# A state-space layer with a feed-forward layer on eight cores: the units of TensorE and ScalarE placed from slot tables, and the convolution's old columns written ahead of the copy

### Which function is being tuned?

```python
def _L0_attn_ref(x, W_in, conv_w, conv_b, W_x, w_dt, b_dt, A_log, D_param, W_out):
    xz = jnp.einsum('bld,ed->ble', x, W_in)
    xc, z = jnp.split(xz, 2, axis=-1)
    xc = xc.transpose(0, 2, 1)
    xc = jax.lax.conv_general_dilated(xc, conv_w, window_strides=(1,), padding=[(d_conv - 1, 0)], ..., feature_group_count=d_inner)
    xc = xc + conv_b[None, :, None]
    xc = jax.nn.silu(xc.transpose(0, 2, 1))
    xp = jnp.einsum('bld,ed->ble', xc, W_x)
    delta = jax.nn.softplus(xp[..., -1:] * w_dt + b_dt)
    B_in = xp[..., :d_state]
    C = xp[..., d_state:2 * d_state]
    A = -jnp.exp(A_log)
    dA = jnp.exp(delta[..., None] * A)
    dBx = (delta * xc)[..., None] * B_in[:, :, None, :]
    # scan over l: h = dA_t * h + dBx_t ; y_t = einsum('bdn,bn->bd', h, C_t)
    y = ys.transpose(1, 0, 2) + D_param * xc
    y = y * jax.nn.silu(z)
    return jnp.einsum('ble,de->bld', y, W_out)

def _L0_ffn_ref(x, W1, b1, W2, b2, scale):
    lt = jax.lax.dynamic_slice_in_dim(x, LORA_TOKEN_INDEX, LORA_DIM, axis=1)
    even, odd = lt[:, ::2, :], lt[:, 1::2, :]
    m1 = (even[:, :4, :, None] * odd[:, :4, None, :]).reshape(Bx, Hx, Dx)
    m2 = (even[:, 4:, :, None] * odd[:, 4:, None, :]).reshape(Bx, Dx, Hx)
    h = jnp.einsum('bsd,hd->bsh', x, W1) + scale * jnp.einsum('bsd,bhd->bsh', x, m1) + b1
    h = jax.nn.gelu(h, approximate=False)
    return jnp.einsum('bsh,oh->bso', h, W2) + scale * jnp.einsum('bsh,boh->bso', h, m2) + b2

x = _layernorm(x + _L0_attn_ref(x, ...))      # x: 16 x 2048 x 1024, d_inner 2048, 16 states
x = _layernorm(x + _L0_ffn_ref(x, ...))       # hidden 4096
```

### What does the change do?

- `x_slots`, `post_slots` and `post_items` with their regular spacing give way to four tables of text, one for TensorE and one for ScalarE, each for the first chunk and for the others. A bar ends a slot; a token is a unit (X1.2 is the projection of tile 2 of the next chunk, O, F and D are output projection, feed-forward up and down of the chunk before, E and L the two steps of delta, V the transposed tile). ScalarE does its units in the order written, no longer sorted by kind within a slot. The units behind the last scan keep their order.
- A unit of TensorE may be given a bank that ScalarE empties up to two slots later in its own order. GELUs are placed one unit at a time instead of in pairs.
- The three old columns ahead of a convolution tile are written by GpSimd before ScalarE's copy of the tile (`before_cols`), and kept for the next chunk afterwards (`keep_cols`); the convolution waits for both directly.
- The decays have 12 tiles instead of 10, and ScalarE makes them 4 slots ahead instead of 3. The diagonal matrices of the first chunks lie in the space of `hh`.

```diff
--- before.py
+++ after.py
@@ -38,8 +38,9 @@
 NXC = 20
 NY = 20
 NZ = 3
-NDA = 10
+NDA = 12
 NHM = 3
+LEAD = 4
 
 
 C_ALOG, C_WDT, C_BDT, C_CB, C_CWD, C_B1, C_SCL, C_EPS, C_M1, C_M2, N_PRM = \
...
+PE_MAIN = """
+X1.0 | X2.0 X1.1 | | P X2.1 | V.1 Z.1 | O.0.0.0 | O.0.0.1 O.0.1.0 | | O.0.1.1 O.0.2.0 | | X1.2 O.0.2.1 |
+O.0.3.0 | X2.2 O.0.3.1 | O.1.0.0 | X1.3 | V.2 O.1.0.1 | S.0.1 | O.1.1.0 | Z.2 | Z.3 | X2.3 O.1.1.1 V.3 |
+O.1.2.0 | X1.4 | O.1.2.1 | O.1.3.0 | O.1.3.1 | LA U.0 | X1.5 | V.4 F.0.0 | LB F.0.1 | S.1.1 X2.4 | X2.5 |
+Z.4 F.0.2 | | F.0.3 F.0.4 | | F.0.5 X1.6 V.5 | F.0.6 | | F.0.7 | | X1.7 | F.0.8 F.0.9 | | Z.5 |
+F.0.10 F.0.11 | V.6 X2.6 | Z.6 X2.7 | F.0.12 | F.0.13 | X1.8 | F.0.14 | T.0.0 | F.0.15 | V.7 | X1.9 T.0.1 |
+D.0.0.0 D.0.0.1 | | D.0.0.2 | D.0.0.3 X2.8 | Z.7 X1.10 | V.8 | Z.8 X2.9 | | D.0.1.0 | D.0.1.1 D.0.1.2 |
+D.0.1.3 | | X1.11 D.0.2.0 | D.0.2.1 V.9 | D.0.2.2 | D.0.2.3 | Z.9 | D.0.3.0 | D.0.3.1 X2.10 | | X2.11 |
+Z.10 D.0.3.2 | D.0.3.3 V.10 | | X1.12 U.1 | F.1.0 | X1.13 F.1.1 | | S.0.2 V.11 F.1.2 | F.1.3 | X2.12 |
+Z.11 X2.13 | F.1.4 | F.1.5 | F.1.6 | F.1.7 | | X1.14 V.12 F.1.8 | | F.1.9 | X1.15 | F.1.10 | F.1.11 F.1.12 |
+| Z.12 F.1.13 | | X2.14 V.13 | X2.15 Z.13 | T.1.0 | | F.1.14 F.1.15 | | D.1.0.0 D.1.0.1 T.1.1 |
+V.14 D.1.0.2 | | D.1.0.3 | D.1.1.0 | D.1.1.1 | D.1.1.2 | PB | V.15 | PC Z.14 Z.15 | D.1.1.3 | | D.1.2.0 |
+D.1.2.1 D.1.2.2 | D.1.2.3 | | D.1.3.0 D.1.3.1 V.16 | D.1.3.2 | D.1.3.3 | | | | Z.16 |
+"""
+ACT_MAIN = """
+X1.0 | E.1 | L.1 X2.0 X1.1 | V.1 P | | X2.1 Z.1 | | | | | O.0.0 | O.0.1 X1.2 O.0.2 E.2 | L.2 QP | O.0.3 | | |
+YP X1.3 V.2 E.3 | L.3 | O.1.0 X2.2 | S.0.1 | Z.2 Z.3 X2.3 | | Q.0.1 V.3 O.1.1 | X1.4 | | O.1.2 |
+O.1.3 LA E.4 | L.4 U.0 | | X1.5 V.4 E.5 | L.5 LB | F.0.0 F.0.1 S.1.1 | X2.4 X2.5 Z.4 | | | |
+F.0.2 F.0.3 F.0.4 F.0.5 | V.5 X1.6 | E.6 | L.6 | | | F.0.6 F.0.7 X1.7 | Q.1.1 | F.0.8 F.0.9 |
+Z.5 F.0.10 F.0.11 V.6 Z.6 X2.6 X2.7 | | F.0.12 F.0.13 | X1.8 | | | E.7 | L.7 F.0.14 V.7 F.0.15 | | | | | | |
+T.0 E.8 | L.8 X1.9 X2.8 Z.7 X1.10 D.0.0 E.9 | L.9 V.8 X2.9 | | | | D.0.1 | | X1.11 | Z.8 V.9 | D.0.2 | | |
+E.10 | L.10 | | X2.10 Z.9 | X2.11 Z.10 | | V.10 | | D.0.3 | U.1 E.11 | L.11 X1.12 X1.13 | F.1.0 F.1.1 |
+S.0.2 | Q.0.2 | V.11 F.1.2 F.1.3 X2.12 Z.11 X2.13 E.12 | L.12 | F.1.4 F.1.5 | | | F.1.6 X1.14 F.1.7 | V.12 |
+| | F.1.8 Y.0 F.1.9 | X1.15 E.13 | L.13 | F.1.10 F.1.11 | | | F.1.12 F.1.13 Z.12 V.13 X2.14 X2.15 Z.13 E.14 |
+L.14 | | | F.1.14 F.1.15 | | | T.1 | E.15 | L.15 V.14 | | | | D.1.0 | PB V.15 B | PC N | Z.14 | | | | |
+E.16 | L.16 | Z.15 D.1.1 | V.16 | | D.1.2 | D.1.3 | | Z.16 |
+"""
+
+
+def item_of(token, p):
+
+    name, *n = token.split(".")
+    n = [int(x) for x in n]
+    g = p * NDT + n[0] if n else 0
+    if name in ("X1", "X2", "PB", "PC", "B", "N"):
+        kind = {"PB": "PR2", "PC": "PR3", "B": "BNC", "N": "DTREP"}.get(name, name)
+        return (kind, p + 1, *n) if p + 1 < NC else None
+    if name in ("Z", "V", "E", "L"):
+        return ({"V": "VT", "E": "DEL", "L": "LN"}.get(name, name), g) if g < G else None
+    c = p - 1
+    if name in ("P", "QP", "YP"):
+        return ({"P": "ST", "QP": "RSTD", "YP": "STORE"}[name], c - 1, 1, 2)[:4 if name != "YP" else 3] if c > 0 else None
+    if c < 0 or name in ("LA", "LB") and c % CPS:
+        return None
+    if name in ("LA", "LB"):
+        return "LR" + name[1], c // CPS
+    if (name, len(n)) in (("O", 2), ("D", 2), ("T", 1)):
+        n.append({"O": 1, "D": 3, "T": 1}[name])
+    return ({"O": "OUT", "F": "F1", "D": "F2", "S": "ST", "U": "UT", "T": "T2", "Q": "RSTD", "Y": "STORE"}[name], c, *n)
+
+
+def lay(text, p, at):
+
+    s = p * CS
+    for token in text.split():
+        if token == "|":
+            s += 1
+            continue
+        it = item_of(token, p)
+        if it is not None:
+            at[s].append(it)
...
+    for p in range(NC):
+        lay(PE_MAIN if p else PE_FIRST, p, pe)
+        lay(ACT_MAIN if p else ACT_FIRST, p, act)
...
+    for s in sorted(act):
+        for it in act[s]:
+            kind = it[0]
+            if kind == "X1":
+                pool[s - 1].append(("PRE",) + it[1:])
+                if it[1] % CPS < CPS - 1:
+                    pool[s].append(("SAVE",) + it[1:])
+                if it[1] <= 1:
+                    pool[s - 1].append(("CD",) + it[1:])
+            elif kind in ("OUT", "F2"):
+                pool[s + 1].append(("RB",) + it[:4])
...
     for s in act:
-        for it in act[s]:
-            emptied[bank_key(it)] = s
-            if it[0] == "F1":
-                emptied[("F1", it[1], it[2], it[3] - 1)] = s
+        for i, it in enumerate(act[s]):
+            emptied[bank_key(it)] = (s, i)
             if it[0] == "LRA":
-                emptied[("LRA2", it[1])] = s
-    until = [-10 ** 9] * 3
+                emptied[("LRA2", it[1])] = (s, i)
+    until = [(-10 ** 9, 0)] * 3
     count = [0] * 3
     of = {}
     for s in sorted(pe):
@@ -235,7 +287,7 @@
                 if key in of:
                     continue
                 j = min(range(3), key=lambda k: until[k])
-                assert until[j] <= s, (it, s, until)
+                assert until[j][0] <= s + 2, (it, s, until)
                 of[key] = (j, count[j])
                 count[j] += 1
                 until[j] = emptied[key]
...
-    cdiag = [nc.alloc_sbuf_tensor(f"cdiag{j}", [P, 4 * P], BF16) for j in range(2)]
-    ddiag = [nc.alloc_sbuf_tensor(f"ddiag{j}", [P, P], BF16) for j in range(2)]
...
+    cdiag = [hh[:, j * 4 * P:(j + 1) * 4 * P] for j in range(2)]
+    ddiag = [hh[:, (8 + j) * P:(9 + j) * P] for j in range(2)]
...
-            t.wait_ge(s_halo, n + 1)
+            t.wait_ge(s_pre, n + 1)
+            t.wait_ge(*emptied(("X1", c, j)))
...
         def xpre_copy(it):
             n = it[1] * NDT + it[2]
             ps = bank(it)
-            if n >= 2:
-                s_.wait_ge(s_halo, n - 1)
+            c2, j2 = divmod(n - 2, NDT)
+            if n >= 2 and c2 % CPS < CPS - 1:
+                s_.wait_ge(s_save, n_save(c2, j2))
...
-            for v in (u - 1, u):
-                ps = bank(("F1", c, h, v))
-                for e in range(2):
-                    m = 2 * v + e
-                    i = s_.activation(hh[:, m * TH:(m + 1) * TH], ps[:, e * TH:(e + 1) * TH], AF.Gelu,
-                                      bias=prm[:, C_B1 + m:C_B1 + m + 1])
-                i.then_inc(free(("F1", c, h, v)), 1)
+            ps = bank(it)
+            if (c, h, u) == (0, 0, 0):
+                s_.wait_ge(s_yq, 4 * (NDT - 1) + 1)
+            for e in range(2):
+                m = 2 * u + e
+                i = s_.activation(hh[:, m * TH:(m + 1) * TH], ps[:, e * TH:(e + 1) * TH], AF.Gelu,
+                                  bias=prm[:, C_B1 + m:C_B1 + m + 1])
+            i.then_inc(free(it), 1)
...
-            for it in its:
-                if it[0] == "X2":
+                elif kind == "X2":
                     xc_silu(it)
-                elif it[0] == "Z":
+                elif kind == "Z":
                     z_silu(it)
-            for it in its:
-                if it[0] == "F1":
+                elif kind == "F1":
                     gelu(it)
-            for it in its:
-                if it[0] == "DEL":
+                elif kind == "DEL":
                     delta_exp(it[1])
-                elif it[0] == "BNC":
+                elif kind == "LN":
+                    delta_ln(it[1])
+                elif kind == "RSTD":
+                    rstd_of(it)
+                elif kind == "BNC":
                     c_store(it[1])
-                elif it[0] == "DTREP":
+                elif kind == "DTREP":
                     dt_spread(it[1])
-                elif it[0] == "STORE":
+                elif kind == "STORE":
                     store(it)
-            if 0 <= s + 3 < G * NP:
-                decays(s + 3)
-            for it in its:
-                if it[0] == "DEL":
-                    delta_ln(it[1])
-                elif it[0] == "RSTD":
-                    rstd_of(it)
+            if 0 <= s + LEAD < G * NP:
+                decays(s + LEAD)
...
-        def halo_cols(it):
+        def before_cols(it):
+
+            _, c, j = it
+            n = c * NDT + j
+            if n >= 2:
+                bank, k = bank_of[("X2",) + divmod(n - 2, NDT)]
+                p.wait_ge(s_full[bank], k + 1)
+            if c % CPS == 0:
+                p.memset(xpre[n % 2][:, 0:4], 0.0).then_inc(s_pre, 1)
+            else:
+                p.wait_ge(s_save, n_save(c - 1, j))
+                p.tensor_copy(xpre[n % 2][:, 1:4],
+                              halo[(c - 1) % 2][:, j * 4:j * 4 + 3]).then_inc(s_pre, 1)
+
+        def keep_cols(it):
 
             _, c, j = it
             n = c * NDT + j
             p.wait_ge(*emptied(("X1", c, j)))
-            if c % CPS < CPS - 1:
-                p.tensor_copy(halo[c % 2][:, j * 4:j * 4 + 3], xpre[n % 2][:, T + 1:T + 4])
-            if c % CPS == 0:
```

(103 more changed lines are left out.)

### Where does the old version spend its time?

The page is one execution under the profiler, slowest core; times in us unless marked ns, Lnnn a source line. Parts: engine busy times, 40 slices in busy tenths (PEclk is TensorE's granted clock), DMA queues, the critical chain, the costliest instruction groups (busy, mean ns, idle before and its releaser), DMA issues.

```text
span 3665.8 us, 72241 instructions; the slowest of 8 cores (3642.7 to 3665.8 us)
## 1 busy us (share of the span) xinstructions
PE 3125.9 (85%) x21688; PEld 2065.9 (56%) x21688; DVE 3074.1 (84%) x2688; ACT 2816.3 (77%) x4264; POOL 940.2 (26%) x1331
## 2 busy tenths in 40 slices
PE   6666578988989889989889889899889888788897
PEld 2333245656656556666566556666556565565676
DVE  0999978889989899999989899898999899898600
ACT  4777667887888968888888978978788877878332
POOL 6222313022421133120431234211430224101132
PEclk9888789999999999999999999999999999998998
DMA  7468788546545465446545465455544444443576
GB/s 117 70 95 104 119 168 169 144 140 157 157 125 143 131 159 150 135 130 170 151 134 145 128 165 148 119 148 147 165 139 143 138 133 137 117 123 111 158 226 181
DMA packets 300965, 517.04 MB, mean 141 GB/s; under 512 B 45784, under 2 KB 97368, under 8 KB 299104
## 3 DMA queue, kind: packets, MB, share of 16 engines
q1 hardware_dynamic: 268544, 421.07, 40.3%
q0 software_dynamic: 13984, 72.32, 12.8%
q10 hardware_dynamic: 18064, 19.02, 1.9%
HBM read 550.90 MB, written 57.29 MB: 166 GB/s over the span
## 4 chain that ended last, share of the span: by engine, by line
PE 42%; DVE 19%; ACT 19%; issue 16%; DMA 2%; POOL 1%; DVEq 1%; ACTq 1%; SPq 0%; POOLq 0%
DVE hq L1014 13%; PE ps_f L710 7%; PE ps_f L674 7%; ACT da L859 7%; PE ps_dbx L528 6%; PE ps_f L560 6%; PE ps_y L548 5%; DVE hm L1024 5%; ACT L859 3%; ACT hh L919 2%; PE ps_f L616 2%; ACT L919 1%; DMA wr<-w_scr 1%; PE ps_f L575 1%; ACT L792 1%
## 5 line engine op out<-in xcount | busy, mean ns | idle before, releaser
L1014 DVE TENSOR_TENSOR_SCAN hq<-da,state,ps_dbx 128x512 bf16<-128x512 f16 x1536 | 1855.1, 1262 | 244.4 <-PE ps_dbx L528 209.4
L859 ACT ACTIVATE da<-delta,prm_sb 128x512 f16<-128x512 f32 x2048 | 1349.7, 713 | 135.8 <-DVE hq L1014 124.4
L528 PE MATMUL ps_dbx<-dp,vt 128*128 128x256 bf16 x4096 | 639.3, 281 | 261.8 <-DVE hq L1014 257.0
L1014 DVE TENSOR_TENSOR_SCAN hq<-da,ps_dbx 128x512 bf16<-128x512 f16 x512 | 585.0, 1197 | 131.6 <-PE ps_dbx L528 130.9
L528 PEld LDWEIGHTS ps_dbx<-dp,vt 128*128 128x128 bf16 x4096 | 378.0, 100 | 493.4 <-issue 403.0
L1024 DVE TENSOR_TENSOR hm<-hq,crep 128x2048 bf16<-128x2048 bf16 x512 | 641.5, 1253 | 0.2 <-DVE hq L1014 0.2
L548 PE MATMUL ps_y<-hm,cst_sb 128*128 128x512 bf16 x2048 | 562.4, 400 | 2.9 <-DVE hm L1024 2.9
L674 PE MATMUL ps_f<-y,wr 128*128 128x256 bf16 x4096 | 500.3, 277 | 67.8 <-ACT hh L919 25.6
L1147 POOL CAST state<-hq 128x4 f32<-128x4 bf16 x384 | 71.7, 187 | 1805.6 <-DVE hm L1024 1805.6
L560 PE MATMUL ps_f<-xT,wr 128*128 128x512 bf16 x2048 | 498.7, 388 | 42.0 <-DMA wr<-wts 16.5
L674 PEld LDWEIGHTS ps_f<-y,wr 128*128 128x128 bf16 x4096 | 398.6, 99 | 171.3 <-issue 97.8
(11 more groups left out here) (92 smaller groups left out, 2549.5 us busy)
## 6 DMA issues: line engine op xcount, KB each, us to landing
wr<-w_scr SPq DMA_DIRECT2D x1487, 256.0 KB, 3.0
w_scr<-wts POOLq DMA_DIRECT2D x30, 1024.0 KB, 12.8
crep<-c_scr POOLq DMA_DIRECT2D x32, 512.0 KB, 4.1
outT<-rr ACTq DMA_DIRECT2D x16, 1024.0 KB, 5.7
wr<-wts POOLq DMA_DIRECT2D x49, 256.0 KB, 5.4
wr<-w_scr SPq DMA_DIRECT2D x96, 128.0 KB, 2.5
xt_scr<-xt POOLq DMA_DIRECT2D x8, 1024.0 KB, 12.8
wr<-xt_scr SPq DMA_DIRECT2D x64, 128.0 KB, 3.3
```

The lines of the kernel that those rows point to most:

```text
L528: i = t.matmul(ps_dbx[s % 2][:, tb * 256:(tb + 1) * 256], vt[g % 2][:, tb * P:(tb + 1) * P], dp[:, k * 1024 + tb * 256:k * 1024 + (tb + 1) ...
L859: s_.activation(da[:, (e % NDA) * T:(e % NDA + 1) * T], delta[g % 2][:], AF.Exp, scale=a_col(dt, 2 * k + n)).then_inc(s_da, 1)
L1014: v.tensor_tensor_scan(hq[:, at:at + T], da[:, (e % NDA) * T:(e % NDA + 1) * T], ps_dbx[s % 2][:, n:2 * T:2], first, OP.mult, OP.add).then ...
```

### How long did it take before?

| | |
|---|---|
| time, median of 3 runs | 3662.59 us (3660.92 to 3675.15) |
| span of the profiled execution, slowest of 8 cores | 3665.8 us (cores: 3642.7 to 3665.8) |
| TensorE busy | 3125.9 us, 85% |
| VectorE busy | 3074.1 us, 84% |
| ScalarE busy | 2816.3 us, 77% |
| GpSimd busy | 940.2 us, 26% |
| chain that ended last | PE 42%, DVE 19%, ACT 19%, issue 16% |

### What was predicted before the run?

The prediction took VectorE and TensorE, in lockstep and each waiting for the other, to bound the body. From 3662.6 us it took 95 for products and 20 for decays, together 115, giving 3548 us, 8 times in 10 between 3430 and 3670.

### What happened to the run time?

Faster: a run takes 2.8% less time than it did.

The changed kernel takes 3562.2 us (median of 4 runs; the kernel before beside it 3668.9 us), a ratio of 0.9718 with a 95% interval of 0.969 to 0.9746: 2.8% faster, about 103 us. The span of the profiled execution fell from 3665.8 to 3553.9 us.

The account below looks back on a forecast made before the run.

Parts of the forecast that it names:

- evener slots of TensorE: In the body: evening the slots' load takes somewhat over a third of VectorE's 256.7 us of waits for TensorE's products, 95 us.
- mostly off the path: ScalarE, seven chunks: 28 returns and as many loads out go, 56 x 1.283 = 72 us, mostly not shortening the run.
- More tiles and a longer lead: Two more decay tiles and a lead of 4 slots take 20 of VectorE's 32.4 us of waits for ScalarE's decays.
- The column copies: GpSimd's copies leave the chain to convolution: at most 40.6 us of TensorE's waits, counted within the products' waits, not added.
- The start and the tail stay: The start, a wait of 83.7 us, and the tail behind the last scan, 200 us without VectorE, remain.
- TensorE may stand on full banks: Opposite case: TensorE's waits for ScalarE grow by 80 us, time about 3740 us; slower by over 0.5% was given 0.17.

### Why was the prediction right in its number and wrong in its cause?

**The main cause.** The gain hangs on ScalarE's table loads: they cost the new order far less time than the old one. It was forecast from an evener load of TensorE, which by itself shows no gain. With SiLU and GELU replaced by the identity, which leaves one table load, the old order took 3463.7 us and the new one 3488.5 us: in the seven chunks behind the first the two are level, 2790 against 2786 us on one core, where with the loads the new order was 131 us ahead (2982 against 2851). Put the other way, the loads cost the old order 5.3% or 194 us, for 521 loads, and the new one 1.9% or 69 us, for 443. Those 125 us, less the 22 us by which the new order is slower without loads, are the 103 us measured. The smaller number of loads is not the whole of it: with 84 loads added to the changed kernel, so that it had more than the kernel before (527 against 521), it took 59 us more and was still 44 us faster than the kernel before.

How a load gets to the end of the kernel is seen in the timeline of the kernel before, core 6; the brackets give the idle time ahead of an instruction and what ended it:

```profile
624.24 1.91 PE L674 MATMUL ps_f<-y,wr 128*128 128x256 bf16 x16
...
625.30 2.56 ACT L859 ACTIVATE da<-delta,prm_sb 128x512 f16<-128x512 f32 x4
...
627.88 1.28 ACT L919 ACT_TABLE_LOAD   x1
629.18 1.57 ACT L919 ACTIVATE hh<-ps_f,prm_sb 128x256 bf16<-128x256 f32 x4
630.76 1.28 ACT L859 ACT_TABLE_LOAD   x1
630.97 3.12 PEld L674 LDWEIGHTS ps_f<-y,wr 128*128 128x128 bf16 x16 [3.69 <-issue]
631.00 3.57 PE L674 MATMUL ps_f<-y,wr 128*128 128x256 bf16 x16 [3.54 <-ACT hh L919]
...
634.36 1.06 PE L528 MATMUL ps_dbx<-dp,vt 128*128 128x256 bf16 x4
...
635.80 1.28 DVE L1014 TENSOR_TENSOR_SCAN hq<-da,state,ps_dbx 128x512 bf16<-128x512 f16 x1 [4.52 <-PE ps_dbx L528]
```

The load keeps the GELUs back by 1.28 us, the GELUs keep the PSUM bank, TensorE stands 3.54 us before the up-projection that wants that bank (1.28 of them are the load), and the products behind it come late: VectorE idles 4.52 us. TensorE pays twice, since after that standstill its 16 matmuls take 3.57 us where they took 1.91 us shortly before: it works at the lower of its two clocks (1.2 against 2.4 GHz; the granted clock is 0.50 from 631.00 to 634.57 us). In the seven chunks (core 1) the clock records of the old order show 174 us at the lower clock, those of the new order 113; without loads they show 102 and 79. The waits of the same stretch say the same for the whole: with the loads taken out of the old order, TensorE's waits for ScalarE fell from 133.9 to 15.7 us, and VectorE's waits for products from 246.9 to 98.5 us.

The Trainium skill, page ScalarE: Activation LUTs, section Table sets: the hidden batching unit, says that functions are loaded in named sets, that one set holds exponential and logarithm, and that the identity is in every set. The traces agree: the kernel before has no load in front of its 128 logarithms, which follow exponentials, and the identity needs none. The same page, section What ACT_TABLE_LOAD costs, puts 1283 ns on a load and about 1380 ns more on a drain with it. The first agrees, 1283 ns in every row; the second does not show up here: in the timeline above the decays end at 627.86 us, the load starts at 627.88 us, 1.28 us long, and the GELUs start at 629.18 us; over all loads of the kernel before, the median from the end of the instruction ahead to the start of the one behind is 1.31 us. The measurement decides: 1.3 us a switch.

Point by point:

- **"TensorE and VectorE wait for each other, and evener slots of TensorE take a third of VectorE's 256.7 us."** The wait for products did fall, by 115.5 us in all (340.4 to 224.9), more than the 95 us forecast. The cause given for it failed as the cause of the gain. Spacing does matter: with the down-projection's units pushed together in pairs, all else equal, the changed kernel lost 1.5%, some 55 us. But without table loads the new order is no faster in the seven chunks. It still saves 45 us of the waits for products there (98.5 to 53.8 on one core, against 246.9 to 107.0 with loads), and gives most of them back: 11 us more waits for decays, and 24 us in VectorE's product with C (1288 ns each in place of 1234). VectorE is busy for 96 to 97% of that stretch without loads, so a gain from spacing that shows only beside other delays is not ruled out.
- **"The table loads save 72 us of ScalarE's, mostly off the path."** This is the step that failed, in its second half. The number was right where it was worked out: 57 loads went from the seven chunks, 56 forecast (22 more went from the first chunk, which became slower all the same). But loads were on the path, through the PSUM banks: putting 84 loads into the changed kernel cost it 59 us, and taking all out of the kernel before won 194 us. The prediction gave no reason for "off the path". ScalarE's busy share (77%) and VectorE's direct wait for it (32.4 us) suggest it, but its main effect stood one engine further, as TensorE's waits for banks and then VectorE's wait for products.
- **"More tiles and a longer lead take 20 of the 32.4 us that VectorE waits for decays."** Mis-sized: the change took 2.9 us (29.5 left), and the kernel before with this part alone kept 31.0 us of waits and its time (ratio 1.0025, 0.9989 to 1.0061). The part is needed, since the waits of the new tables close in a circle with 10 tiles and a lead of 3, but it pays nothing itself.
- **"The column copies are no term of their own."** Right. With that part alone the time stayed (ratio 0.9993, 0.9974 to 1.0011): the convolution's 49.6 us of waits for GpSimd (the 40.6 us of the prediction are one of two lines) fell to 4.5, and 20.8 us came back as waits for the copy by ScalarE.
- **"The start and the tail stay."** Right for both (first scan at 83.7 and 85.2 us; the tail 218 and 212 us). Overlooked was the first chunk of scans: its new table puts two convolutions and two projections ahead of one product, and it takes 399 us where it took 371. With the old order of both engines put back there alone, the changed kernel was another 26 us faster (ratio 0.9647 in place of 0.9718).
- **"TensorE may stand on full banks, 80 us more."** It did not: in the seven chunks (core 6) its waits for ScalarE fell from 136 to 108 us, those for GpSimd from 48 to 10.

So the sum, 115 us against 103 measured, was close by luck: a term of 95 us for seven chunks that won 131, a decay term of 20 us that was not there, and a first chunk taken as unchanged that lost 27 (core 1) nearly cancel. Its cause was argued, and the runs do not bear it out.

What stays open is why a load costs the new order less. In the seven chunks of core 1 the loads cost the old order 192 us for 470 of them (2982 against 2790), 0.41 us each, and the new order 65 us for 413 (2851 against 2786), 0.16 us each. An estimate from the first of these prices: 57 loads fewer are worth 23 us. By the 0.7 us that each of the 84 added loads cost, at slots chosen without regard to the order, they would be worth 40 us, so the price of a load is no constant. Either way most of the 125 us is the lower price of the loads that stay. Whether that comes from where ScalarE's table puts them, from where TensorE's table puts the units that wait, from banks given out two slots ahead or from the longer lead in the new order, no run separated. Nor did a run tell a load from any other 1.28 us of work on ScalarE.

### What carries over to other kernels?

When an engine drains banks for another one, its busy share and the direct waits for it hide what it costs: follow each wait for a bank one step further. A cause can be tested by taking it out of both kernels, here by a function that needs no table: a gain that came from TensorE's spacing alone would have been left. Then look at what balances: equal times here hid 45 us of waits saved and 35 us lost elsewhere. And compare stage by stage: the total hid a first chunk that had become 29 us slower, and 26 us of the total came back when its old order did.

### What was not expected of the hardware?

A table load of 1283 ns cost the whole kernel between 0.16 us (69 us for 443 in the new order) and 0.7 us (84 added to it), although ScalarE was busy for only 76 to 77% of the span. And a stall of TensorE goes on costing after it ends: after 3.54 us without work the granted clock was 0.50, and 16 matmuls took 3.57 us where another 16 of the same line had taken 1.91.
